# Attention scores of three attention stages: key and query parts placed by GpSimd, causal zeros by selects, value weights joined ahead

## The chip, the cores and the metric

One Trainium2 chip, 8 cores. A batch of four sequences is computed, one to each pair of cores; both cores of a pair do the same work, and every core holds all weights. No core talks to another. The metric is the device time in microseconds of the slowest core for one execution.

## The reference, cut to what matters

Each core takes one sequence of 512 tokens with 128 features through seven stages. Shown are the parts that the change touches.

```python
def _mla(h, Wq, Wdkv, Wuk, Wuv, Wo):            # stages mla1, mla2: 16 heads of 8, causal
    q = (h @ Wq); c = h @ Wdkv; k = c @ Wuk; v = c @ Wuv
    scores = einsum('bqhd,bkhd->bhqk', q, k) / sqrt(hd)
    scores = where(tril, scores, -1e9)
    a = softmax(scores, axis=-1)
    return einsum('bhqk,bkhd->bqhd', a, v).reshape(B, S, D) @ Wo
def _L0_attn_ref(x, w_qkv, w_proj, b_proj):     # stage att: 16 heads of 8, not causal
    attn = softmax(q * scale @ k^T, axis=-1)
    return (attn @ v) @ w_proj + b_proj
def _L1_ffn_ref(X, Wr, Wqkv, Wo):               # stages mosa1, mosa2: each of 8 experts takes its 64 best tokens
    topk_vals, topk_I = top_k(sigmoid(X @ Wr^T), 64)
    Q, K, V = split(Xg @ Wqkv[e]); Q, K rotated by position
    A = softmax(where(I_q >= I_k, Q K^T / sqrt(128), -inf))
    Xpre = ((A @ V) * topk_vals) @ Wo[e]        # scattered back and added
x = x + 0.5 * ffn(layernorm(x))     # mla1, then moe1 (8 experts, top 2)
x = x + attn(layernorm(x))          # att
x = x + 0.5 * ffn(layernorm(x))     # mla2, moe2
x = x + 0.5 * mosa(layernorm(x))    # mosa1
x = x + additive(layernorm(x))      # additive, 4 layers
x = x + 0.5 * mosa(layernorm(x))    # mosa2
```

## The kernel before, in words

The stages run one behind another, with all engines meeting between them (`enter` and `leave`): setup 0 to 4.3 us, mla1 to 73, moe1 to 107, att to 181, mla2 to 243, moe2 to 277, mosa1 to 322, additive to 410, mosa2 to the end. Everything stays in SBUF; weights come by DMA in setup and mla1, the additive ones in moe2.

An attention is one function, `attention` (L345 on), for both kinds. It works on head pairs, 8 of them, in four quads of two pairs. Queries and keys are kept as sums of bfloat16 parts: each head has a slot of 64 columns (`q_parts`, `k_parts`) with parts of its 8 features in columns 0 to 47 and, on the query side, three parts of the negated row maximum in columns 48 to 50, which meet a -1 on the key side. So one bfloat16 matmul over 64 rows gives score minus maximum. `place` (L673) writes these columns: two casts, two copies that write three parts each, two subtractions, two copies; VectorE does it for heads 0 to 3 and then for heads 4 to 15.

For a head pair p the work goes through these steps:

- turn_max: TensorE turns query and key parts (8 transposes, L781) into the two halves of bank 0; ScalarE copies the queries (L597, `qT_max`) and the keys of either head (L603, `kT`).
- max: for each tile of 128 queries and each head, a matmul over the keys (L807) into a ring of three banks, and VectorE's row maximum (L714 with a mask added in the causal stages, L717 without). In a causal stage tile t has 128 (t+1) keys.
- max_rows: GpSimd splits the maxima into three bfloat16 parts and puts them in their columns (L533 to L542, six small operations).
- turn_q: TensorE turns the queries again, now with maxima, into the query half of bank 0, and VectorE copies them (L723, `qT`).
- score: matmuls keys by queries (L827) into a ring of three banks (4, 5, 6); ScalarE takes the exponential (L614) to `probs`. In a causal stage there are six rounds a pair, four of 512 and two of 256 columns, and the block on the diagonal gets a second matmul that adds a mask of -1e30 (L830, identity times `mask_kq`), eight a pair.
- av: for each quad and key tile, probabilities times values with a column of ones (L842), for the sums; then ScalarE copies (av_out), TensorE turns (o), VectorE divides (o_out).

The order is written by a list of due times, `timed` (L458): a pair's eight max matmuls take eight units, scores begin 13.8 units behind the pair's first, turn_q stands at 10.9. Every engine runs through the same sorted list and does its own part of each step, in order, so a step that waits holds what is queued behind it on its engine. `wait_x_free` (L489) makes a turn into bank 0 wait for the copies of the turn before, whichever kind that was. TensorE also issues matmuls of zeros into an unused bank (`keep_clock`, L133) where it would be idle: 8 behind the first turn of each attention, 4 ahead of the first turn_q.

Behind the steps of a causal stage GpSimd computes `y`, the normed x that the stage's output is added to (L553, L556), and VectorE adds the projection (L748). In mla1 GpSimd also makes the masks and clears `v_ones` ahead of the steps (`make_masks`, `MlaFold.pool`).

In a mosa stage, behind the softmax, TensorE multiplies values by probabilities (L1618) into `avT`, ScalarE and VectorE copy it (L1369, L1475), TensorE multiplies by the output weights (L1629), ScalarE and VectorE scale by the softmax sums (L1376, L1479), and the scatter matmuls follow (L1639). In mosa1 rows of the additive stage's weights (`fold_rows` 3) stand between L1618 and L1629.

The expert stages begin with 8 matmuls of zeros, while VectorE and GpSimd work out the norm.

## Time and profile before

| what | us |
|---|---|
| runs shown (2), median | 457.75 and 472.58, 465.16 |
| profiled execution, its own time | 458.28 |
| its span on the slowest core (core 3) | 456.5 |
| spans of all cores | 453.2 to 456.5 |
| TensorE busy, share of the span | 414.7, 91% |
| VectorE | 286.0, 63% |
| ScalarE | 229.8, 50% |
| GpSimd | 121.6, 27% |

Engine names in the rows: PE is TensorE (PEld its weight loads), DVE VectorE, ACT ScalarE, POOL GpSimd. A line of a timeline has the start, the duration, engine, source line, operation, what it writes and reads, the count of merged instructions, and in brackets the idle time of the engine before it and what ended it. Ends of matmuls are modelled, and merged instructions overlap, so that a start-to-start distance tells more of TensorE's pace than a duration.

### The profile page before, as it was taken

The page shows a single profiled execution, that of the slowest core. Times are in us where ns is not written, and L with a number is a line of the kernel's source. Part 1 is how long each engine was busy: PE and PEld are TensorE (multiplying, and loading weights), DVE is VectorE, ACT ScalarE, POOL GpSimd, SP SyncE. Part 2 cuts the span into 40 slices and gives each one's busy share as a digit, 9 for nine tenths or more (in the row PEclk, how much of TensorE's full clock was granted, in tenths as well). Part 3 has the DMA queues.
Part 4 walks back from the last instruction along what each step waited for, and adds up shares of the span by engine and source line. Part 5 has one row for each costly group of instructions (what it writes and reads, how often), then busy time and mean ns, then how long its engine had stood idle before and what let it go on. Part 6 is the DMA issues. An engine that isn't in the chain of part 4 may idle for free.

```text
span 456.5 us, 9097 instructions; the slowest of 8 cores (453.2 to 456.5 us)
## 1 busy us (share of the span) xinstructions
PE 414.7 (91%) x3159; PEld 259.9 (57%) x3159; DVE 286.0 (63%) x1089; ACT 229.8 (50%) x504; POOL 121.6 (27%) x310
## 2 busy tenths in 40 slices
PE   8978888999899999989889999999899999897796
PEld 3544445677333323545445777776687878573275
DVE  5867734338988852867735238953758585828842
ACT  2677763426499864677663334333263636251121
POOL 4221151621011130111141004401535263527000
PEclk9999999999999999999999999999999999989999
DMA  5750000000000000000000971000000000000000
GB/s 118 192 156 3 2 1 0 1 1 2 0 2 0 2 1 1 0 2 2 1 2 3 232 191 40 0 3 1 2 2 0 1 2 0 2 0 1 0 3 24
DMA packets 13949, 11.40 MB, mean 25 GB/s; under 512 B 1288, under 2 KB 12880, under 8 KB 13904
## 3 DMA queue, kind: packets, MB, share of 16 engines
q1 hardware_dynamic: 13216, 10.50, 8.8%
q8 instruction: 25, 0.41, 0.4%
q10 hardware_dynamic: 688, 0.33, 0.3%
q14 instruction: 20, 0.16, 0.1%
HBM read 10.56 MB, written 0.26 MB: 24 GB/s over the span
## 4 chain that ended last, share of the span: by engine, by line
PE 59%; DVE 22%; issue 7%; ACT 6%; POOL 5%; DMA 1%; DVEq 0%; POOLq 0%; ACTq 0%
PE bank L1157 6%; PE bank L842 6%; PE bank L133 5%; PE bank L1142 5%; PE bank L781 3%; PE bank L2420 3%; DVE masked L714 3%; PE bank L827 3%; PE bank L2454 3%; DVE att_rowmax L717 3%; PE bank L807 3%; DVE mosa_work L1419 3%; DVE mosa_best L1417 2%; PE bank L2380 2%; PE bank L1639 2%
## 5 line engine op out<-in xcount | busy, mean ns | idle before, releaser
L714 DVE CUSTOM_DVE_ANT_0 masked<-bank,mask_wide 128x128 bf16<-128x128 f32 (+3 forms) x128 | 57.3, 487 | 23.8 <-PE bank L807 22.9
L133 PE MATMUL bank<-blank 128*128 128x512 bf16 x245 | 64.9, 383 | 4.1 <-DVE mosa_work L1419 3.3
L614 ACT ACTIVATE mla_probs<-bank 128x512 f32<-128x512 f32 (+1 forms) x96 | 48.0, 530 | 24.6 <-PE bank L830 23.3
L717 DVE TENSOR_REDUCE att_rowmax<-bank 128x1 f32<-128x512 f32 x64 | 40.6, 683 | 8.1 <-PE bank L807 8.1
L614 ACT ACTIVATE att_probs<-bank 128x512 f32<-128x512 f32 x64 | 35.0, 614 | 11.2 <-PE bank L827 11.0
L133 PEld LDWEIGHTS bank<-blank 128*128 128x128 bf16 x245 | 22.4, 101 | 26.1 <-DVE mosa_work L1419 7.3
L807 PE MATMUL bank<-attn_kT,mla_qT_max 128*128 128x128 bf16 (+3 forms) x128 | 34.4, 301 | 2.3 <-DVE mla_rowmax L714 1.4
L1157 PEld LDWEIGHTS bank<-expert_w,moe_hidden 128*128 128x128 f32 x256 | 30.6, 192 | 7.8 <-issue 5.7
L827 PE MATMUL bank<-mla_qT,attn_kT 128*128 128x512 bf16 (+3 forms) x128 | 33.5, 300 | 0.0
L1038 ACT ACTIVATE moe_hidden<-bank 128x512 f32<-128x512 f32 x32 | 17.2, 596 | 30.0 <-PE bank L1142 29.9
L1095 DVE SCALAR_TENSOR_TENSOR y<-bank,moe_gates,y 128x128 f32<-128x128 f32 x48 | 13.5, 344 | 28.9 <-PE bank L1157 28.9
L1157 PE MATMUL bank<-expert_w,moe_hidden 128*128 128x128 f32 x256 | 31.0, 276 | 0.4 <-ACT moe_hidden L1038 0.4
L781 PE MATMUL bank<-identb,attn_q_parts 128*128 128x128 bf16 x192 | 18.8, 220 | 13.0 <-POOL attn_q_parts L542 9.9
L1142 PE MATMUL bank<-moe_hT,expert_w 128*128 128x512 f32 x64 | 29.9, 595 | 0.0
L781 PEld LDWEIGHTS bank<-identb,attn_q_parts 128*128 128x128 bf16 x192 | 12.1, 97 | 28.7 <-POOL attn_q_parts L542 19.4
L603 ACT COPY attn_kT<-bank 64x512 bf16<-64x512 bf16 x48 | 27.8, 579 | 0.3
L807 PE MATMUL bank<-attn_kT,att_qT_max 128*128 128x512 bf16 x64 | 23.7, 381 | 1.9 <-DVE att_rowmax L717 1.6
L827 PE MATMUL bank<-att_qT,attn_kT 128*128 128x512 bf16 x64 | 23.9, 383 | 1.1 <-ACT att_probs L614 0.8
L830 PE MATMUL bank<-mask_kq,identb 128*128 128x128 bf16 x128 | 24.5, 219 | 0.0
L533 POOL CAST mla_nm_hi<-mla_rowmax 128x8 bf16<-128x8 f32 x16 | 3.0, 189 | 79.3 <-DVE mla_rowmax L714 79.3
L842 PE MATMUL bank<-mla_probs,attn_v_ones 128*32 128x512 f32 (+3 forms) x256 | 21.8, 441 | 0.0
L827 PEld LDWEIGHTS bank<-mla_qT,attn_kT 128*128 128x128 bf16 x128 | 12.5, 98 | 9.4 <-issue 2.9
(406 smaller groups left out, 866.0 us busy)
## 6 DMA issues: line engine op xcount, KB each, us to landing
mosa_w_qkv<-in_L_ffn_Wqkv SPq DMA_DIRECT2D x1, 1536.0 KB
expert_w<-in_L_ffn_w SPq DMA_DIRECT2D x1, 1024.0 KB, 9.3
add_wp<-in_L_attn_Wp SPq DMA_DIRECT2D x4, 256.0 KB, 6.9
add_w<-in_L_attn_W SPq DMA_DIRECT2D x4, 256.0 KB, 7.4
add_w<-in_L_attn_W SPq DMA_DIRECT2D x1, 1024.0 KB, 9.6
mosa_w_out<-in_L_ffn_Wo SPq DMA_DIRECT2D x1, 512.0 KB
add_wqk<-in_L_attn_Wq SPq DMA_DIRECT2D x1, 512.0 KB, 6.2
add_wqk<-in_L_attn_Wk SPq DMA_DIRECT2D x1, 512.0 KB, 6.9
```

Of the source, the lines that this page charges most:

```text
L133: pe.matmul(bank[:, :], k.blank[:, 0:P], k.blank[:, :], start=True, stop=True)
L603: ins = act.copy(kT[own, p % KEY_BUFS, i - 1, :], TK[own, :])
L614: act.activation(probs[:, g % 2, 2 * (p % 2) + j, at[kt]:at[kt] + w], S2[n % 3][:, 0:w], ACT.Exp).then_inc(probs_sb.sem, 1)
L714: dve.tensor_tensor_reduce(k.masked[:, n % 4, 0:keys(t)], S1[n % 3][:, 0:keys(t)], k.mask_wide[:, N - keys(t):N], 1.0, NEG, ALU.add, ALU.m ...
L717: dve.tensor_reduce(row, S1[n % 3][:, 0:keys(t)], AX.X, ALU.max).then_inc(max_read.sem, 1)
L781: ins = pe.transpose(dst[:, P * t:P * t + P], parts[:, t, 2 * p:2 * p + 2, :].rearrange("p h s -> p (h s)"), k.identb[:, :])
L807: ins = pe.matmul(S1[n % 3][:, 0:keys(t)], qT_max[:, p % QUERY_BUFS, P * t:P * t + P], kT[:, p % KEY_BUFS, j, 0:keys(t)], start=True, stop ...
L827: ins = pe.matmul(out[:, col:col + w], kT[:, p % KEY_BUFS, j, P * kt:P * kt + P], qT[:, buf, p % 2, q_from(kt):N], start=True, stop=not ca ...
L830: ins = pe.matmul(out[:, col:col + P], k.identb[:, :], k.mask_kq[:, :], start=False, stop=True)
L842: ins = pe.matmul(AV[32 * j:32 * j + 32, q_from(kt):N], v_ones[:, kt, 4 * g + j, :], probs[:, g % 2, j, at[kt]:at[kt] + w], start=kt == ke ...
L1142: ins = pe.matmul(hid_bank(e, c)[:, :], w1[:, e, P * c:P * c + P], hT[:, :], start=True, stop=True)
L1157: ins = pe.matmul(dst, hidden[:, e % 2, c, P * t:P * t + P], w2[:, e, c, :], start=c == 0, stop=c == CH - 1)
```

## The change

- `place` works on quads and on a given engine. VectorE places quad 0 only. GpSimd places quad 1 ahead of its steps, once quad 0 is placed, quad 2 behind the maxima of pair 0, and quad 3 behind those of pair 1 (due 7.2 units in).
- For pair 0, the keys are turned into bank 4, and VectorE copies them, one head at a time; ScalarE copies only the queries. The fillers behind the turn are 2 instead of 8. Pair 3's turn is due at 14.5 instead of 13.7.
- `max_rows` writes the parts straight to their columns: four operations instead of six.
- Causal stages only: the tiles of the maxima go from the widest to the narrowest (`max_tile`). The queries with maxima are turned into the next bank of the score ring, in place of bank 0 (`s2_bank`, `wait_s2_free`). The mask matmuls on the diagonal are gone; GpSimd sets zeros in the probabilities by an affine select for each round, and the value matmuls wait for that, due 3.0 units (2.0 in the last quad) behind instead of 2.3 (1.5).
- `mask_kq` is gone; `v_ones` is cleared in the setup.
- Experts' value weights: in moe1 TensorE turns the 8 value blocks (128x128, f32) where the 8 fillers were, and ScalarE copies them (2 copies of 512 columns); in moe2 it multiplies them by the output weights, and ScalarE copies the products over the value part of `w_qkv`, again two copies. In the mosa stages the value matmuls then give V Wo, and the probabilities multiply it directly: the 16 small matmuls of L1618 and both copies of `avT` are gone. `fold_rows` 3 comes behind the projection in mosa1.

```diff
+        FIRST_TK = bank[4][:, 0:256].bitcast(BF16)
...
+        def max_tile(i):
+            return NT - 1 - i if causal else i
...
-            timed.append((max(first - 10.3, -2 + 4.5 * p), ("turn_max", p)))
-            timed += [(max(first - 9.3, -1 + 4.5 * p) + 0.8 * i, ("turn_max_out", p, i)) for i in range(3)]
-            timed += [(first + 2 * t + j, ("max", p, t, j)) for t in range(NT) for j in range(2)]
-            timed += [(first + 7.1, ("max_rows", p)), (first + 10.9, ("turn_q", p)), (first + 11.9, ("turn_q_out", p))]
+            turning = 14.5 if p == 3 else max(first - 10.3, -2 + 4.5 * p)
+            timed.append((turning, ("turn_max", p)))
+            timed += [(turning + 1 + 0.8 * i, ("turn_max_out", p, i)) for i in range(3)]
+            timed += [(first + 2 * i + j, ("max", p, i, j)) for i in range(NT) for j in range(2)]
+            timed += [(first + 7.1, ("max_rows", p)), (first + 10.9, ("turn_q", p)), (first + (11.9 if p else 10.95), ("turn_q_out", p))]
+            if p < len(HEAD_GROUPS) - 2:
+                timed.append((first + 7.2, ("place", p + 2)))
             timed += [(first + START + r * 8 / R, ("score", p, r)) for r in range(R)]
+            timed += [(first + START + (r + 1) * 8 / R, ("select", p, r)) for r in range(R)]
         for g in range(QUADS):
             last = 8 * (2 * g + 1) + START
             ends = [last + (r + 1) * 8 / R for kt in key_order
                     for r in range(R) if (1, kt) in [c[:2] for c in rounds[r]]]
             final = g == QUADS - 1
-            timed += [(e + (1.5 if final else 2.3), ("av", g, kt)) for e, kt in zip(ends, key_order)]
+            behind = 2.0 if final and causal else 1.5 if final else 3.0 if causal else 2.3
+            timed += [(e + behind, ("av", g, kt)) for e, kt in zip(ends, key_order)]
...
+        in_x = ("x_turned", "turn_max") if causal else ("x_turned", "turn_max", "turn_q")
+        in_s2 = [s for s in steps if s[0] == "score" or causal and s[0] == "turn_q"]
+        place_s2 = {s: i for i, s in enumerate(in_s2)}
...
+                if at[0] == 0:
+                    eng.wait_ge(first_q, 1)
+                else:
+                    eng.wait_ge(k_sb.sem, k_sb(0, at[0]))
...
+        def place(eng, i):
+            hs = HEAD_GROUPS[i]
...
+            eng.tensor_copy(slot(q_parts, 1), heads(rest, 0))
+            eng.tensor_copy(slot(k_parts, 3), heads(rest, 1)).then_inc(split[i], 1)
+            eng.tensor_copy(slots(k_parts, 0), thrice(hi, 1))
+            eng.tensor_copy(slots(q_parts, 2), thrice(hi, 0))
+            eng.wait_ge(split[i], 1)
+            eng.tensor_tensor(slot(q_parts, 0), heads(rest, 0), slot(q_parts, 1), ALU.subtract)
+            eng.tensor_tensor(slot(k_parts, 4), heads(rest, 1), slot(k_parts, 3), ALU.subtract)
+            eng.tensor_copy(slot(k_parts, 5), slot(k_parts, 3))
+            eng.tensor_copy(slot(q_parts, 5), slot(q_parts, 1)).then_inc(parts_placed[i], 1)
+        def s2_bank(*step):
+            return S2[place_s2[step] % 3]
+        def wait_s2_free(eng, *step):
+            i = place_s2[step] - 3
+            if i < 0:
+                return
+            was = in_s2[i]
+            if was[0] == "turn_q":
+                eng.wait_ge(q_sb.sem, q_sb(0, was[1] + 1))
+            else:
+                eng.wait_ge(probs_sb.sem, probs_sb(0, R * was[1] + was[2] + 1))
+        def turned_queries(p):
+            return s2_bank("turn_q", p)[:, 0:256].bitcast(BF16) if causal else XQ
...
-                    pool.tensor_copy(nm_hi[:, hs, :], rowmax[:, hs, :]).then_inc(max_part.sem, 1)
+                    pool.tensor_copy(rows(0), rowmax[:, hs, :]).then_inc(max_part.sem, 1)
                     pool.wait_ge(max_part.sem, max_part(b, 3 * p + 1))
-                    pool.tensor_tensor(nm_rest[:, hs, :], rowmax[:, hs, :], nm_hi[:, hs, :],
-                                       ALU.subtract).then_inc(max_part.sem, 1)
-                    pool.tensor_copy(rows(0), nm_hi[:, hs, :])
-                    wait_apart(max_part, max_part(b, 3 * p + 2))
-                    pool.tensor_copy(nm_mid[:, hs, :], nm_rest[:, hs, :]).then_inc(max_part.sem, 1)
+                    pool.tensor_tensor(nm_rest[:, hs, :], rowmax[:, hs, :], rows(0), ALU.subtract).then_inc(max_part.sem, 1)
+                    pool.wait_ge(max_part.sem, max_part(b, 3 * p + 2))
+                    pool.tensor_copy(rows(1), nm_rest[:, hs, :]).then_inc(max_part.sem, 1)
-                    pool.tensor_tensor(rows(2), nm_rest[:, hs, :], nm_mid[:, hs, :], ALU.subtract)
-                    pool.tensor_copy(rows(1), nm_mid[:, hs, :]).then_inc(max_rows.sem, 1)
+                    pool.tensor_tensor(rows(2), nm_rest[:, hs, :], rows(1), ALU.subtract).then_inc(max_rows.sem, 1)
+                def select_step(b, p, r):
+                    n, g = R * p + r, p // 2
+                    kts = [c[1] for c in rounds[r]]
+                    own = probs[:, g % 2, 2 * (p % 2) + rounds[r][0][0], :]
+                    blocks = own.rearrange("p (b c) -> p b c", c=P)
+                    first, last = at[kts[0]] // P, at[kts[-1]] // P
+                    own = blocks[:, first:last + 1:max(last - first, 1), :]
+                    pool.wait_ge(probs_sb.sem, probs_sb(b, n + 1))
+                    pool.affine_select(out=own, in_=own, compare_op=ALU.is_ge, fill=0.0, base=0,
+                                       pattern=[[0, len(kts)], [1, P]], channel_multiplier=-1).then_inc(causal_sb.sem, 1)
                 if fold:
                     make_masks(pool, k)
-                    fold.pool(pool)
-                run(pool, {"max_rows": max_rows_step})
+                pool.wait_ge(parts_placed[0], 1)
+                place(pool, 1)
+                run(pool, {"max_rows": max_rows_step, "place": lambda b, i: place(pool, i),
+                           **({"select": select_step} if causal else {})})
...
-                        act.copy(qT_max[:, p % QUERY_BUFS, :], TQ[:, :])
+                        ins = act.copy(qT_max[:, p % QUERY_BUFS, :], TQ[:, :])
+                        if p == 0:
+                            ins.then_inc(first_q, 1)
+                        return
+                    if p == 0:
                         return
                     if i == 1
...
+                place(dve, 0)
+                dve.wait_ge(turned_max.sem, 1)
+                for j in range(2):
+                    own = slice(SLOT * j, SLOT * j + SLOT)
+                    dve.tensor_copy(kT[own, 0, j, :], FIRST_TK[own, :]).then_inc(first_keys, 1)
...
-                    turn(TK, k_parts, p).then_inc(turned_max.sem, 1)
+                    turn(TK if p else FIRST_TK, k_parts, p).then_inc(turned_max.sem, 1)
                     if p == 0:
-                        keep_clock(pe, k, bank[6], 8)
-                def max_step(b, p, t, j):
-                    if p == 0 and t == 0 and j == 0:
+                        keep_clock(pe, k, bank[6], 2)
+                def max_step(b, p, i, j):
+                    n, t = 8 * p + 2 * i + j, max_tile(i)
+                    if n == 0:
                         pe.wait_ge(rest_sb.sem, rest_sb(b, NT))
                         pe.wait_ge(v_sb.sem, v_sb(b, NT))
-                    if t == 0 and j == 0:
-                        pe.wait_ge(k_sb.sem, k_sb(b, p + 1))
-                    n = 8 * p + 2 * t + j
+                    if p == 0 and i == 0:
+                        pe.wait_ge(first_q, 1)
+                        pe.wait_ge(first_keys, j + 1)
+                    elif i == 0 and j == 0:
+                        pe.wait_ge(k_sb.sem, k_sb(b, p))
...
+                    if causal:
+                        wait_s2_free(pe, "turn_q", p)
+                    else:
+                        wait_x_free(pe, x_was)
+                    turn(turned_queries(p), q_parts, p).then_inc(turned_q.sem, 1)
                 def score_step(b, p, r):
-                    n, buf = R * p + r, (p // 2) % 2
+                    buf = (p // 2) % 2
                     if r == 0:
                         pe.wait_ge(q_sb.sem, q_sb(b, p + 1))
-                    if n >= 3:
-                        pe.wait_ge(probs_sb.sem, probs_sb(b, n - 2))
+                    wait_s2_free(pe, "score", p, r)
                     for j, kt, col in rounds[r]:
                         w = N - q_from(kt)
-                        out = S2[n % 3]
+                        out = s2_bank("score", p, r)
                         ins = pe.matmul(out[:, col:col + w], kT[:, p % KEY_BUFS, j, P * kt:P * kt + P],
-                                        qT[:, buf, p % 2, q_from(kt):N], start=True, stop=not causal)
-                        if causal:
-                            ins = pe.matmul(out[:, col:col + P], k.identb[:, :], k.mask_kq[:, :],
-                                            start=False, stop=True)
+                                        qT[:, buf, p % 2, q_from(kt):N], start=True, stop=True)
                     ins.then_inc(score_ps.sem, 1)
                 def av_step(b, g, kt):
                     done = max(r for r in range(R) if kt in [c[1] for c in rounds[r]])
-                    pe.wait_ge(probs_sb.sem, probs_sb(b, R * (2 * g + 1) + done + 1))
+                    ready = causal_sb if causal else probs_sb
+                    pe.wait_ge(ready.sem, ready(b, R * (2 * g + 1) + done + 1))
...
+def turn_values(pe, k, banks):
+    for g in range(2):
+        for i in range(VALUE_GROUP):
+            ins = pe.transpose(banks[g][:, D * i:D * i + D], k.w_qkv[:, VALUE_GROUP * g + i, 2 * D:3 * D], k.ident[:, :])
+        ins.then_inc(k.values_ps, 1)
+def join_values(pe, k, banks):
+    for g in range(2):
+        for i in range(VALUE_GROUP):
+            e = VALUE_GROUP * g + i
+            ins = pe.matmul(banks[g][:, D * i:D * i + D], k.w_vT[:, e, :], k.w_out[:, e, :], start=True, stop=True)
+        ins.then_inc(k.values_ps, 1)
...
-                keep_clock(pe, k, bank[7], 8)
+                if name == "moe1":
+                    turn_values(pe, k, VALUES)
+                else:
+                    join_values(pe, k, VALUES)
...
-                for i in range(PAIRS):
-                    for e2 in range(2):
-                        rows = slice(MK * e2, MK * e2 + MK)
-                        ins = pe.matmul(AVT[e2][:, MK * i:MK * i + MK], v[rows, i, :], probsT[rows, i, :],
-                                        start=True, stop=True)
-                        if i == PAIRS - 1:
-                            ins.then_inc(s_aps, 1)
-                if make_rot:
-                    fold_rows(pe, k, SCORES[0], 3)
-                pe.wait_ge(s_asb, 2)
                 pe.wait_ge(s_scatter, PAIRS)
                 for e in range(E):
                     i, half = e // 2, slice(MK * (e % 2), MK * (e % 2) + MK)
                     h, at = i // (PAIRS // 2), D * (i % (PAIRS // 2))
-                    ins = pe.matmul(PRE[h][half, at:at + D], avT[:, e % 2, i, :], w_out[:, e, :], start=True, stop=True)
+                    ins = pe.matmul(PRE[h][half, at:at + D], probsT[half, i, :], v[half, i, :], start=True, stop=True)
                     if at and e % 2:
                         ins.then_inc(s_pps, 1)
-                keep_clock(pe, k, AVT[0], 3)
+                if make_rot:
+                    fold_rows(pe, k, SCORES[0], 3)
+                    keep_clock(pe, k, bank[6], 1)
+                else:
+                    keep_clock(pe, k, bank[6], 3)
```

## Rows read from the trace of the kernel before

**Rows 1.** The page's first line: span and instructions of the slowest core.

```profile
span 456.5 us, 9097 instructions; the slowest of 8 cores (453.2 to 456.5 us)
```

**Rows 2.** Windows, mla1: us; PE, PEld, DVE, ACT, POOL busy; PEclk, DMA share, GB/s.

```profile
25.00:60.00 35.00, 30.60 (x303) 17.18 (x300) 24.59 (x108) 26.01 (x54) 6.59 (x36) 1.00 0.12 33
```

**Rows 3.** Waits of 25 to 60 us: total us, times, longest us.

```profile
PEld bank L781 <- POOL attn_q_parts L542: 6.9, 6, 1.4
```

**Rows 4.** Timeline of mla1, GpSimd: start us, us, engine, line, operation [idle before].

```profile
21.80 0.19 POOL L533 CAST mla_nm_hi<-mla_rowmax 128x8 bf16<-128x8 f32 x1 [8.46 <-DVE mla_rowmax L714]
...
61.58 0.19 POOL L533 CAST mla_nm_hi<-mla_rowmax 128x8 bf16<-128x8 f32 x1 [4.33 <-DVE mla_rowmax L714]
```

**Rows 5.** Timeline of one head pair of mla2, all engines.

```profile
201.70 0.60 ACT L614 ACTIVATE mla_probs<-bank 128x512 f32<-128x512 f32 x1 [0.88 <-PE bank L830]
...
202.53 0.69 DVE L714 CUSTOM_DVE_ANT_0 masked<-bank,mask_wide 128x512 bf16<-128x512 f32 x1
...
203.14 0.28 DVE L714 CUSTOM_DVE_ANT_0 masked<-bank,mask_wide 128x128 bf16<-128x128 f32 x1
...
203.39 0.19 POOL L533 CAST mla_nm_hi<-mla_rowmax 128x8 bf16<-128x8 f32 x1 [4.05 <-DVE mla_rowmax L714]
...
203.60 0.42 DVE L714 CUSTOM_DVE_ANT_0 masked<-bank,mask_wide 128x256 bf16<-128x256 f32 x1
...
204.34 1.79 ACT L614 ACTIVATE mla_probs<-bank 128x512 f32<-128x512 f32 x4
...
204.72 0.40 PE L781 MATMUL bank<-identb,attn_q_parts 128*128 128x128 bf16 x4 [0.15 <-POOL attn_q_parts L542]
...
204.95 0.27 PE L807 MATMUL bank<-attn_kT,mla_qT_max 128*128 128x256 bf16 x1
...
205.26 0.42 DVE L714 CUSTOM_DVE_ANT_0 masked<-bank,mask_wide 128x256 bf16<-128x256 f32 x1 [1.22 <-PE bank L807]
```

**Rows 6.** Timeline of mla1's start, all engines.

```profile
16.20 0.59 ACT L597 COPY mla_qT_max<-bank 128x512 bf16<-128x512 bf16 x1 [1.19 <-PE bank L781]
...
18.26 0.29 DVE L714 CUSTOM_DVE_ANT_0 masked<-bank,mask_wide 128x128 bf16<-128x128 f32 x1 [0.43 <-PE bank L807]
...
25.43 0.60 ACT L614 ACTIVATE mla_probs<-bank 128x512 f32<-128x512 f32 x1 [2.47 <-PE bank L830]
```

**Rows 7.** Lines by form, GpSimd: count, busy us, mean ns of one.

```profile
L556 POOL TENSOR_SCALAR y<-x,mla_mv,mla_scale 128x128 f32<-128x128 f32 x8 | 6.3, 797 | 0.2
...
L537 POOL COPY attn_q_parts<-mla_nm_hi 128x8 bf16<-128x8 bf16 x16 | 3.5, 217 | 0.0
...
L553 POOL TENSOR_TENSOR mla_scale<-mla_var,mla_half 128x4 f32<-128x4 f32 x2 | 2.0, 1018 | 0.0
...
L1323 POOL TENSOR_TENSOR add_bpf_rows<-add_rows,add_bf_rows 128x128 f32<-128x128 f32 x4 | 1.6, 432 | 23.4 <-ACT add_rows L1918 23.4
...
L918 POOL TENSOR_SCALAR_AFFINE_SELECT select<-select 32x256 bf16<-32x256 bf16 x2 | 0.8, 408 | 0.1
...
L274 POOL TENSOR_SCALAR_AFFINE_SELECT mask_wide<-mask_wide 128x128 f32<-128x128 f32 x1 | 0.3, 292 | 0.1
```

**Rows 8.** Timeline of mla1's end: last exponentials, first addition to y.

```profile
66.90 0.66 ACT L614 ACTIVATE mla_probs<-bank 128x256 f32<-128x256 f32 x2 [0.45 <-PE bank L830]
...
72.12 0.80 DVE L748 TENSOR_TENSOR y<-bank,y 128x256 f32<-128x256 f32 x2 [1.79 <-PE bank L880]
```

**Rows 9.** Timeline of mosa2, TensorE.

```profile
445.97 1.11 PE L1618 MATMUL bank<-mosa_probsT,mosa_v 64*128 64x64 f32 x16
...
447.60 1.09 PE L1629 MATMUL bank<-mosa_w_out,mosa_avT 128*64 128x128 f32 x16 [0.52 <-DVE mosa_avT L1475]
```

**Rows 10.** Timeline of moe2's start, ScalarE.

```profile
246.10 1.06 ACT L1029 ACTIVATE moe_hT<-bank,g 128x256 f32<-128x256 f32 x2 [4.29 <-PE bank L1129]
```

**Rows 11.** Windows: the additive stage near 402 us, columns as in rows 2.

```profile
398.00:402.00 4.00, 2.46 (x10) 1.74 (x11) 2.15 (x9) 1.74 (x4) 2.31 (x4) 0.89 0.00 0
402.00:406.00 4.00, 4.00 (x16) 3.33 (x15) 0.00 (x0) 2.78 (x7) 1.18 (x2) 0.68 0.00 0
```

107 lines of the change are left out of this document (47 added, 60 removed).

## The prediction, made before the change was run

> **What bounds the kernel now.** I read the page first: the profiled execution spans 456.5 us on the slowest core and took 458.28 us by its own time, so 1.8 us lie around the span [rows 1]. The two runs shown are 457.75 and 472.58 us, median 465.16; the profiled one stands 1.5% below that median and beside the faster run, and all sums here are made against 458.28. A measurement of this kernel can tell about 2% (9.2 us) from no change.
>
> The table of windows gives the middle of mla1, the first of two causal attentions [rows 2]. No engine is full there: of 35 us TensorE is busy 30.6 by modelled ends, ScalarE 26.0, VectorE 24.6, GpSimd 6.6. So a chain across engines sets the pace. The table of waits for that stretch names it [rows 3]: TensorE's weight loads waited 6.9 us for GpSimd's rows of maxima at the turning of the queries (L781). The pace of a head pair is the distance between GpSimd's starts on the maxima [rows 4]: 21.80 to 61.58 us is 39.8 us for 7 pairs, 5.68 each. mla2 runs the same program on other weights and is taken at the same pace.
>
> The timeline of one pair of mla2 shows the mechanism [rows 5]. VectorE ends pair p's last maxima, and GpSimd starts at 203.39; TensorE can turn the queries at 204.72, issues the next max matmul at 204.95, and VectorE resumes at 205.26: 1.87 us. Three max matmuls of the next pair stand ahead of the turning, but they are the narrow ones (128, 128, 256 keys), which VectorE ends early, so it idles 1.22 us in each pair.
>
> **The change part by part.**
>
> Reversed order of the causal maxima. Now 512, 512 and 384 keys stand ahead of the turning. One 512 takes 0.61 us from its start to the next one's (202.53 to 203.14 [rows 5]); with 384 at some 0.48 the cover is 1.70 us. GpSimd's chain loses two of its six operations, copies of 0.22 each (L537 [rows 7]), which overlap a little and leave strided writes to the others: 0.3 us, so the chain is 1.57 and VectorE's idle time of 1.22 is covered. What is late next? VectorE needs 24.59/35 x 5.68 = 4.0 us a pair [rows 2]. TensorE: 5.68 less 6.9/6.2 = 1.1 of waiting is 4.6, less the eight masks. A mask has the shape of a turn, 128x128, and four of these issue in 0.23 us (204.72 to 204.95 [rows 5]): 0.057 each, 0.45 a pair, which leaves 4.15. ScalarE: 201.70 to 204.34 + 1.79 = 206.13 is 4.43 us without a gap [rows 5], plus a 0.47 us copy of outputs each second pair: 4.66. So ScalarE becomes the floor, 4.66 us, and the ceiling is today's 5.68. TensorE does 30.6 of 35 today where it is nearly the bound, and such interlocked engines do not reach their floor; 4.66/0.93 gives 5.0, my value, nearer to the floor because the idle time has one cause and its cover is larger than it. Gain: 7 x 0.68 = 4.8 us in each causal stage. The ends are 0 and 7 x 1.0 = 7.1.
>
> Queries in the score ring. Turning the queries no longer shares bank 0 with the next pair's turn, which removes TensorE's wait for VectorE's copy. It takes one of three score banks for a moment, so the scores behind it wait for an exponential two back instead of three. ScalarE needs 1.79/4 = 0.45 us for each [rows 5] and a score is ready about 0.4 us after issue; two banks just feed it. Counted in the 5.0; if they don't feed it, 0.2 to 0.4 us a pair comes back.
>
> First pair. Today TensorE's turns end, ScalarE copies queries at 16.20 (0.59 us) and then the two key halves, and VectorE sees its first scores at 18.26 [rows 6]. Now VectorE copies the keys beside ScalarE, done at about 17.0, and the query copy ends at 16.79; the first max matmul starts there, is 512 wide (0.38 us), and VectorE starts at 17.25: 1.0 us earlier in each of the three attentions. This needs VectorE free at 16.2, which it is, since heads 4 to 15 go to GpSimd. The maxima of pair 0 then end 1.2 us earlier in the causal stages. Six filler matmuls (of 8) go with it; they lay beside ScalarE's copies and cost nothing. For the non-causal att, bounded between 1.0 (this start) and 2.3 (what the first exponential gains, from 25.43 to about 23.1, as query copy and turn no longer wait on each other), I take 1.5, since the body there keeps its order.
>
> Placing on GpSimd. One quad is two casts, two copies of 384, two subtractions and two copies of 128 elements. From GpSimd's rows [rows 7]: an operation with one input takes 0.29 on 128 elements and 0.41 on 256 (selects; so about 0.50 on 384, and copies and casts taken the same), a subtraction of 128 takes 0.43: 3.1 us. First quad: from about 15.3 (the first turn's start, 0.9 us ahead of 16.20) to 18.4, needed by pair 2's turn near 19.5: hidden. Second: right behind the maxima of pair 0, before those of pair 1, 5 us later: hidden. Third: 3.1 us behind the maxima of pair 1, then five selects of pair 0 that have piled up, 2.1 us, then the maxima of pair 2: 1.0 + 3.1 + 2.1 = 6.2 against 5.0. So these come about 1.2 us late, once in each causal stage; I charge 1.0. Without cover (all three quads on the path) it would be 9 us a stage.
>
> Selects. Four of 128x128 at 0.29 and two of 256 columns at 0.41 [rows 7]: 2.0 us a pair, with GpSimd's maxima 3.0 of 5.0. They stand between exponential and value matmul, which are placed later (3.0 steps for 2.3); only at the end does one show. Bounds for a select: 0.29 (same operation) to 0.80 (the f32 GpSimd row of y, also 128x128, with two operations); I take 0.29, being the same operation.
>
> End of the causal stages. Behind the last maxima 0.5 us go (shorter chain, no masks). Then the last select, 0.3. And GpSimd's base y (four operations of 0.80, L556, behind a power of 1.02, L553 [rows 7]) lay under the last scores; now it stands behind the last select. Last exponential at T = 67.56, select T+0.4, a weight scale of some 0.5, power 1.0, four y 3.2: T+5.1. VectorE adds it at T+4.56 today (72.12 [rows 8]), T+4.86 with the select. Cost 0.3 + 0.3 = 0.6 us in mla1, 0.4 in mla2, where the weight scale is missing.
>
> Sum of a causal stage: mla1 1.2 + 4.8 - 1.0 + 0.5 - 0.6 = 4.9; mla2 5.1.
>
> Joined value weights. In mosa2 the matmuls from 445.97 (L1618), the two copies of avT and the wait to 447.60 vanish; the projection starts where L1618 did: 1.6 us [rows 9]. In mosa1 the rows of the additive weights (fold_rows 3) stand between the two; they now run behind the projection but ahead of ScalarE's scaling, so only part is won. Ends 0 and 1.6, I take the middle, 0.8. The joining in the expert stages takes the place of filler matmuls (8 turns; 8 products in 16 instructions, 1.8 us for 1.7) and adds two ScalarE copies of 512 columns (0.6 each, as an exponential) to a ScalarE idle for 4.29 us there [rows 10]; the second copy may end 0.1 us late: -0.1.
>
> The clearing of v_ones moves to the setup, where all wait for x from memory: 0, and 0.2 if that cover fails.
>
> Sum: 4.9 + 5.1 + 1.5 + 1.6 + 0.8 - 0.1 = 13.8 us; 458.28 - 13.8 = 444.5 us.
>
> **The rivals.**
>
> A. The loop stays tied. ScalarE, the ring of two banks and the value matmuls, each a block in TensorE's order, keep the pair at 5.4 to 5.6; the idle time covered on VectorE reappears on score matmuls. For it: ScalarE is idle a quarter of the stretch with three banks [rows 2]. Against it: that idle time follows the chain above (0.88 us ahead of 201.70 [rows 5]). At 5.5 the gain is 14 x 0.18 = 2.5 instead of 9.6: 451.6 us.
>
> B. TensorE's clock. With the fillers and masks gone TensorE is thin at each attention's start. The rows show what can follow: in the additive stage TensorE is busy 2.46 of 4 us, and then the granted clock is 0.68 over 4 us, in part at 1.2 of 2.4 GHz [rows 11]; that is 4 x 0.32 = 1.3 us lost. At 1.3 us in three attentions, the time is 448.4. Against it: pair 0 ran at full clock before, with the same few matmuls. The Trainium skill ("TensorE: Matmul & The Clock Gate", Part 1: The HAM clock gate) has idleness bring the clock down; by that rule the removed fillers are a risk, and the row at 402 agrees.
>
> C. GpSimd takes the chain (slower). Its queue is in order, and the maxima of the next pair stand behind the selects. If a select costs 0.80 for 128 columns, eight blocks are 6.4, with the maxima 7.3 us a pair: GpSimd is the bound, at 1.6 us a pair over today, 14 x 1.6 = 22 us, less the 6 won elsewhere: 474 us. It decides from where selects and maxima exceed 5.68, a block of 0.6. The same end comes if VectorE, reading its mask, blocks GpSimd: +2 us a pair. Against the latter, the maximum over 256 keys took 0.42 us both beside GpSimd's operations (203.60) and alone (205.26) [rows 5]. The Trainium skill ("SBUF — State Buffer", Who interferes with whom) says that a VectorE instruction with one SBUF input doesn't contend with GpSimd; the rows agree.
>
> D. The edits do nothing measurable, as the ends are set by arrival elsewhere: 457.
>
> **How the numbers follow.** Forecast, a pair at 4.7 to 5.3 us: chance 0.62. A 0.21, B 0.08, C 0.06, D 0.03. The forecast's own ends: 14 x 0.3 = 4.2 us either way and att's 0.8, 440 to 449.5. With A and B within, and the floor of 4.66 with no late placing (2 us more) at the low end, the range is 437 to 454. Faster by over 2% (below 449.1) holds for nearly the whole forecast and half of B: 0.66; within 2%: 0.28 (A, D, the other half of B); slower: 0.06 (C). The predicted time is 444.5.
>
> **What would show it.** Right: GpSimd's starts on the maxima 5.0 us apart, first at 20.6; VectorE's gap of 1.22 gone and ScalarE busy over 90% in the middle; selects of 0.29 and 0.41; first exponential near 23.1; one late start at pair 2; a wait for y (L556) ahead of the last additions; L1629's successor 1.6 us earlier in mosa2. Wrong: a pace over 5.4, selects or placings much dearer than their rows, or a granted clock below 1 in the first 5 us of an attention.

## The result, and the profile after

The changed kernel takes 455.16 us (median of 11 runs, 450.01 to 455.44) beside 465.76 for the kernel before (10 runs, 457.75 to 503.01). The ratio is 0.991, 95% interval 0.9875 to 0.9946, so 0.5% to 1.3% faster. 444.5 us was forecast, with a range of 437 to 454: the direction was right, the size was not, and the time is outside the range. Five of the ten runs of the kernel before took 472 us or more, a slower state that single executions of either kernel can be in, in which some cores pass some 160 us at a granted clock of 0.81; the ratio leaves such executions out, and every duration below is read on a core without that clock.

The profiled execution took 455.14 us. Its page opens with this line (before: [rows 1]), and the view of the cores gives each core's span and granted clock:

```profile
span 453.3 us, 8813 instructions; the slowest of 8 cores (444.8 to 453.3 us)
```

```profile
core: us from the first to the last instruction, mean granted TensorE clock
core 0: 444.8 us, clock 1.000
...
core 2: 453.3 us, clock 0.985
core 3: 446.2 us, clock 0.996
```

The reader is to see two different results. Before, the cores ended within 453.2 to 456.5; core 4, which ran at the upper clock level from some 6 us to its last stage, ended at 453.2. After, such a core (core 0) ends at 444.8, which is 8.4 us earlier, but the slowest gains only 3.2. The metric is the slowest core. (The mean clock alone doesn't find such a core; the last part says why.)

**The loop.** GpSimd's starts on the maxima in mla1, core 3 (before: [rows 4]):

```profile
18.68 0.22 POOL L586 CAST attn_q_parts<-mla_rowmax 128x8 bf16<-128x8 f32 x1 [3.04 <-DVE mla_rowmax L759]
22.60 0.22 POOL L586 CAST attn_q_parts<-mla_rowmax 128x8 bf16<-128x8 f32 x1 [0.23 <-DVE mla_rowmax L759]
27.96 0.22 POOL L586 CAST attn_q_parts<-mla_rowmax 128x8 bf16<-128x8 f32 x1
34.15 0.22 POOL L586 CAST attn_q_parts<-mla_rowmax 128x8 bf16<-128x8 f32 x1 [1.72 <-DVE mla_rowmax L759]
39.15 0.22 POOL L586 CAST attn_q_parts<-mla_rowmax 128x8 bf16<-128x8 f32 x1 [0.88 <-DVE mla_rowmax L759]
45.70 0.22 POOL L586 CAST attn_q_parts<-mla_rowmax 128x8 bf16<-128x8 f32 x1 [1.72 <-DVE mla_rowmax L759]
...
55.89 0.22 POOL L586 CAST attn_q_parts<-mla_rowmax 128x8 bf16<-128x8 f32 x1 [1.27 <-DVE mla_rowmax L759]
```

37.2 us for 7 pairs is 5.32 each, for 5.68 before and 5.0 forecast. Moreover the distances alternate: 5.0 and 6.55. The windows from start to start (columns as in [rows 2]) show the two kinds of pair, and the waits of 22 to 57 us (before: [rows 3]) who waits:

```profile
34.15:39.15 5.00, 4.64 (x44) 2.79 (x43) 4.47 (x20) 4.48 (x10) 2.69 (x10) 1.00 0.00 0
39.15:45.70 6.55, 5.13 (x52) 2.30 (x50) 3.85 (x18) 4.84 (x11) 2.69 (x11) 1.00 0.02 4
```

```profile
DVE masked L759 <- PE bank L855: 8.1, 15, 1.3
ACT mla_probs L682 <- PE bank L877: 7.3, 12, 0.9
...
PEld bank L877 <- ACT mla_probs L682: 4.7, 7, 1.1
PEld bank L826 <- POOL attn_q_parts L592: 4.0, 4, 1.3
```

The weight loads' wait for GpSimd fell from 6.9 us to 4.0, and beside it stand 4.7 us in which TensorE waits for ScalarE to free a score bank. The timeline of the long pair shows what these cost:

```profile
39.75 1.17 ACT L671 COPY attn_kT<-bank 64x512 bf16<-64x512 bf16 x2
...
40.94 1.36 ACT L682 ACTIVATE mla_probs<-bank 128x512 f32<-128x512 f32 x3
...
41.60 0.28 PE L877 MATMUL bank<-mla_qT,attn_kT 128*128 128x256 bf16 x1 [0.72 <-ACT mla_probs L682]
...
41.81 1.07 PE L890 MATMUL bank<-mla_probs,attn_v_ones 128*32 128x512 f32 x8
...
42.81 0.28 PE L855 MATMUL bank<-attn_kT,mla_qT_max 128*128 128x256 bf16 x1
...
43.13 0.42 DVE L759 CUSTOM_DVE_ANT_0 masked<-bank,mask_wide 128x256 bf16<-128x256 f32 x1 [1.32 <-PE bank L855]
```

ScalarE copies keys until 40.92; so its exponentials come late; so a score waits 0.72 us for a bank; behind it in TensorE's order stand the value matmuls (1.07), then the max matmul that VectorE has waited 1.32 us for. VectorE's idle time of 1.22 that was to go ([rows 5]) is gone from its place and stands here.

**The clock.** Windows of core 2 at moe1's start:

```profile
74.00:76.00 2.00, 1.71 (x11) 1.42 (x10) 0.24 (x2) 0.95 (x2) 0.00 (x0) 0.79 0.03 8
76.00:78.00 2.00, 2.00 (x4) 0.99 (x5) 1.25 (x13) 0.59 (x2) 0.00 (x0) 0.50 0.00 0
...
80.00:82.00 2.00, 2.00 (x3) 0.74 (x3) 0.00 (x0) 1.05 (x2) 0.00 (x0) 0.51 0.00 0
```

The granted clock is 0.50, the lower level (1.2 of 2.4 GHz), and moe1 takes 36.6 us there for 33.9. Cores 1, 4 and 7 show the same at 72 to 78 (35.1 us), cores 2 and 4 again in moe2 (35.4 us). No core of before has such a window in an expert stage. What TensorE did ahead of it (before, core 3; then after, core 2):

```profile
73.58 1.89 PE L133 MATMUL bank<-blank 128*128 128x512 bf16 x8
75.36 0.44 PE L1129 MATMUL bank<-ident,moe_h 128*128 128x128 f32 x2
```

```profile
71.53 1.07 PE L987 MATMUL bank<-ident,mosa_w_qkv 128*128 128x128 f32 x8
73.63 0.44 PE L1213 MATMUL bank<-ident,moe_h 128*128 128x128 f32 x2 [1.03 <-DVE moe_h L1138]
```

Where fillers ran until h came, TensorE now turns the value blocks and then stands idle for 1.03 us. All eight cores have this idle time, and four of them the drop.

### The profile page after: what moved, and what is told of

Read it like the earlier page. It is cut to its first block, busy times and chain, and to the rows that moved or that the text cites. A ratio compares the mean times of both kernels' runs of the same rounds, so it can differ in the third digit from the quotient of the medians.

```text
span 453.3 us, 8813 instructions; the slowest of 8 cores (444.8 to 453.3 us)
## 1 busy us (share of the span) xinstructions
PE 402.2 (89%) x2950; PEld 251.1 (55%) x2987; DVE 280.9 (62%) x1069; ACT 228.1 (50%) x500; POOL 168.6 (37%) x428
## 4 chain that ended last, share of the span: by engine, by line
PE 58%; DVE 20%; ACT 11%; issue 4%; POOL 4%; DMA 1%; POOLq 1%; DVEq 0%; another core or an unknown queue 0%; ACTq 0%
PE bank L1226 7%; PE bank L890 6%; PE bank L1241 6%; PE bank L877 4%; DVE att_rowmax L762 4%; PE bank L2494 4%; PE bank L133 3%; ACT mla_probs L682 3%; PE bank L855 3%; PE bank L2528 3%; DVE mosa_work L1501 3%; DVE mosa_best L1499 2%; ACT attn_kT L671 2%; PE bank L826 2%; DVE masked L759 2%
## 5 line engine op out<-in xcount | busy, mean ns | idle before, releaser
L759 DVE CUSTOM_DVE_ANT_0 masked<-bank,mask_wide 128x512 bf16<-128x512 f32 (+3 forms) x128 | 57.4, 488 | 18.4 <-PE bank L855 17.2
L133 PE MATMUL bank<-blank 128*128 128x512 bf16 x190 | 52.3, 383 | 6.2 <-DVE mosa_work L1501 3.3
L682 ACT ACTIVATE att_probs<-bank 128x512 f32<-128x512 f32 x64 | 35.1, 613 | 11.1 <-PE bank L877 10.4
L855 PE MATMUL bank<-attn_kT,mla_qT_max 128*128 128x512 bf16 (+3 forms) x127 | 35.5, 301 | 3.6 <-DVE mla_rowmax L759 1.6
L603 POOL TENSOR_SCALAR_AFFINE_SELECT mla_probs<-mla_probs 128x128 f32<-128x128 f32 (+1 forms) x96 | 30.1, 333 | 16.9 <-ACT mla_probs L682 15.9
L1226 PE MATMUL bank<-moe_hT,expert_w 128*128 128x512 f32 x64 | 34.5, 674 | 0.0
L877 PE MATMUL bank<-mla_qT,attn_kT 128*128 128x128 bf16 (+3 forms) x118 | 28.2, 294 | 5.7 <-ACT mla_probs L682 5.2
L133 PEld LDWEIGHTS bank<-blank 128*128 128x128 bf16 x209 | 18.9, 102 | 22.3 <-DVE mosa_work L1501 7.3
L671 ACT COPY attn_kT<-bank 64x512 bf16<-64x512 bf16 x42 | 24.3, 578 | 0.3
L890 PE MATMUL bank<-mla_probs,attn_v_ones 128*32 128x512 f32 (+3 forms) x256 | 22.2, 442 | 0.9 <-POOL mla_probs L603 0.9
L877 PE MATMUL bank<-att_qT,attn_kT 128*128 128x512 bf16 x60 | 22.3, 383 | 0.6 <-ACT att_probs L682 0.3
L855 PEld LDWEIGHTS bank<-attn_kT,mla_qT_max 128*128 128x128 bf16 x128 | 12.2, 97 | 18.6 <-issue 8.8
```

The lines of the kernel that those rows point to most:

```text
L133: pe.matmul(bank[:, :], k.blank[:, 0:P], k.blank[:, :], start=True, stop=True)
L603: pool.affine_select(out=own, in_=own, compare_op=ALU.is_ge, fill=0.0, base=0, pattern=[[0, len(kts)], [1, P]], channel_multiplier=-1).the ...
L671: ins = act.copy(kT[own, p % KEY_BUFS, i - 1, :], TK[own, :])
L682: act.activation(probs[:, g % 2, 2 * (p % 2) + j, at[kt]:at[kt] + w], s2_bank("score", p, r)[:, 0:w], ACT.Exp).then_inc(probs_sb.sem, 1)
L759: dve.tensor_tensor_reduce(k.masked[:, n % 4, 0:keys(t)], S1[n % 3][:, 0:keys(t)], k.mask_wide[:, N - keys(t):N], 1.0, NEG, ALU.add, ALU.m ...
L855: ins = pe.matmul(S1[n % 3][:, 0:keys(t)], qT_max[:, p % QUERY_BUFS, P * t:P * t + P], kT[:, p % KEY_BUFS, j, 0:keys(t)], start=True, stop ...
```

## The experiments

The measure below is mla2's duration, since mla1 also carries a lottery at the program's start (last part). It is 62.7 us before and 60.2 after, on every core. "Pace" is a seventh of the distance from first to last of GpSimd's starts in mla2: 5.63 before, 5.32 after. "Two middle pairs" are the fourth and fifth of the seven distances in mla2: 11.55 after.

**Fillers at the expert stages**, alone and with two more in the setup:

```diff
                     join_values(pe, k, VALUES)
+                keep_clock(pe, k, bank[5], 5)
```

> The changed kernel with five filler matmuls behind the turned or joined value weights at the start of both expert stages. Theory 1 (TensorE is left idle there since the fillers went, and the granted clock falls on some cores): the windows at 72-78 and 240-250 us go back to a granted clock of 1.0 on every core, the first eight up matmuls (L1226 before the insertion) take 3.7 us on every core instead of 6.6 on core 2, the slowest core ends 2.5 to 3.9 us earlier, ratio to the kernel before 0.982 to 0.986 instead of 0.991. Rival (the drops at the expert stages come from the end of the attention ahead of them, or would strike elsewhere): the windows stay below 1.0 on three or more cores and the ratio stays at 0.990 to 0.992. If the fillers themselves delay the transposes of h, the clean cores lose up to 0.4 us a stage.

Measured: no core has a window at 0.5 in either expert stage. Core 0, 76 to 78 us:

```profile
76.00:78.00 2.00, 2.00 (x6) 0.92 (x6) 1.51 (x16) 0.88 (x2) 0.00 (x0) 1.00 0.00 0
```

moe1 is 33.9 us on the cores not at 0.81, moe2 34.2 to 34.3, so the fillers cost 0.1 there. Whole times without a core at 0.81 are 451.61 and 451.69 us, the slowest cores 449.9 and 450.0. The kernel before has no such run on this chip; on others its runs took 457.8 to 459.7 us and those of the changed kernel 454.2 to 455.8, but for one of 450.0. So 1.3 to 1.8% less than before is an estimate across chips. Theory 1 holds so far. In the profiled run the cores that began at the lower clock level (last part) end at 448.7 and 449.8, the others at 444.1 and 447.5.

> The changed kernel with the five fillers at the start of both expert stages and eight fillers for six in the setup, while x comes from memory. Theory 5 (some cores pass the first stage's start at the lower of the two clock levels, because x came a few tenths of a us later and TensorE was idle in between; that costs 4 us there and no other core): no core has a first stage over 64.5 us, for 67.0 on half of the cores, and the slowest core of a run without disturbance ends at 447 us or less, ratio to the kernel before 0.978 or less. Rival (what decides is elsewhere, at the start of the chip's power-up): half of the cores still take 67 us, and the ratio is that of the expert fillers alone.

Every core was now at the upper level by 7.7 us (fillers at 0.38 us, not 0.63), but all eight then passed 12 to 172 us at 0.81 and took 462.2 or more. The 64.5 us and the ratio were missed (mla1 66.4 to 67.1), and the setup's two fillers were dropped. Theory 5's reason falls too: over all other profiles the first matmul on x starts at 4.43 to 5.38 us on the 94 cores whose second filler behind it is short (0.38 or 0.39 us), and at 4.43 to 5.38 on the 58 where it is longer, so the arrival of x doesn't decide. What the 0.81 goes with is in the last part; its cause stays open.

**The same clock from the other side**: the kernel before without its eight fillers (L1125), which also leaves the attentions as they were.

> The kernel before with the eight filler matmuls at the start of both expert stages taken out, and nothing else. Theory 1 (these fillers alone kept the granted clock up there): windows of the expert stages' first 10 us with a granted clock of 0.5 show on some of the cores that pass the first stage undisturbed, in both expert stages, and such an expert stage takes 35 to 37 us for 33.9. Rival (the thinner end of the changed attention, with masks gone and a wait for y, brings the clock down): no such window, 33.9 on all those cores.

```profile
246.00:248.00 2.00, 1.96 (x10) 1.72 (x10) 0.00 (x0) 0.90 (x2) 0.00 (x0) 0.64 0.04 9
248.00:250.00 2.00, 2.00 (x5) 0.97 (x5) 1.27 (x13) 0.61 (x2) 0.00 (x0) 0.50 0.19 13
250.00:252.00 2.00, 2.00 (x4) 0.97 (x3) 1.34 (x9) 0.95 (x2) 0.00 (x0) 0.50 0.80 264
252.00:254.00 2.00, 2.00 (x4) 0.73 (x4) 0.00 (x0) 1.03 (x2) 0.00 (x0) 0.65 1.06 352
```

That is core 1; all eight cores show it in both stages, moe1 35.0 to 36.2 and moe2 36.7 us (35.1 on core 7). Ratio 1.0095, interval 1.007 to 1.0119. With the expert fillers above this shows the cause from both sides: fillers at this place hold the clock, and the changed attention isn't needed for the drop. The changed kernel once more, on another chip:

> The changed kernel, unchanged. Theory 1 (the expert stages' start is thin without fillers): windows with a granted clock of 0.5 at 72 to 82 and 240 to 250 us on at least three cores, which the two kernels above, with fillers, don't show. Its causal stages: mla2 60.2 us, two pairs 11.54.

Four cores with 0.5 at moe1's start (three asked for), but only core 2 in moe2. mla2 60.2 to 60.3, two middle pairs 11.55, ratio 0.9914 (0.9882 to 0.9946): the first result again.

**What the order of the maxima is worth.** `max_tile` returns i again:

> The changed kernel with the causal maxima in the old order, narrow tiles first (128, 128, 256 keys ahead of the turning), everything else as changed. The prediction's theory (the reversed order is what covers VectorE's wait for the turning): the distance of GpSimd's starts on the maxima goes from 5.32 back to 5.6 to 5.8 us, 2 to 3.5 us a causal stage. Rival (the loop is tied by the in-order TensorE between ScalarE and the value blocks, whatever the order of the maxima): it stays within 0.1 of 5.32.

On three cores mla2 passes at full clock: the pace is 5.73, as expected, and mla2 63.0 us. On the other five the granted clock falls to 0.5 inside mla2 (core 0 at 224 to 228 us); on four of these the last distance grows from 5.97 to some 7.5 and mla2 to 64.6. So the reversed order carries 2.8 us of the stage, 4.4 with the drop, and the stage gained 2.5 in all; without it the other edits lose.

**Queries back in bank 0; masks back, selects gone:**

```diff
-        in_s2 = [s for s in steps if s[0] == "score" or causal and s[0] == "turn_q"]
+        in_s2 = [s for s in steps if s[0] == "score"]
```

> The changed kernel with the turned queries of the causal stages back in bank 0, as in the kernel before; everything else as changed. Theory 2 (the score ring with a turned pair of queries in it is what holds the loop: two banks for the scores): the distance of GpSimd's starts on the maxima falls from 5.32 us to 5.0 or less, ScalarE is busy over 29 of 35 us in the middle of mla1, the time falls by 14 x 0.3 = 4 us, ratio 0.982. Rival a (the value matmuls, four in a block ahead of the max matmuls, hold it): the distance stays within 0.1 of 5.32. Rival b (the ring was worth having): the distance grows by up to 0.3 us, since the next pair's turning waits for VectorE's copy of the queries; ratio 0.995 to 1.0.

> The changed kernel with the causal zeros made as before, by a mask matmul on each score block, and no selects on GpSimd; the order of the steps is kept. Theory (the masks are 0.45 us of TensorE a pair and TensorE is not the bound; the selects lie beside other work): the pace changes by less than 0.1 us a pair, the tail of each attention gains 0.3 to 0.6 us, the late third placing is less late; the time is within 2 us of the changed kernel. Rival (selects between exponential and value matmul, or in GpSimd's queue ahead of the maxima, hold the loop): the pace falls to 5.0 or less and the time by 4 us or more. Rival (TensorE's order is what holds the loop, so that each instruction in it counts): the pace grows by 0.45 to 5.75, time 6 us up.

Queries in bank 0: pace 5.44, mla2 60.9 to 61.0 at full clock. The two middle pairs are even shorter (11.36 for 11.55), but the first three distances are longer (4.28, 5.76, 6.50 for 3.97, 5.36, 6.20). So rival b: the ring was worth 0.7 us. On three cores a drop to 0.5 near 200 us lengthens the second distance further (mla2 61.2 to 61.4). Masks: pace 5.46, mla2 60.5. The pace loses 0.14 and the end wins most of it back; from GpSimd's first start to the end of mla1 it is 49.4 us with either. Each is small; neither holds the loop.

**The order on TensorE**: values spread (four matmuls of a block 0.6 steps apart, in all attentions), values early (2.3 for 3.0), scores late (+0.8), scores early (13.2 for 13.8, with the even blocks below).

> The changed kernel with the four value matmuls of a block no longer issued together but 0.6 steps apart, with max and score matmuls between them, in all three attentions. Theory 3 (a block of four, 1.07 us, stands ahead of the next max matmul while VectorE has nothing to read): VectorE's waits of 0.9 to 1.3 us for such a matmul shrink to 0.3 or less, two in each period of two pairs, so that a pair takes 5.32 less 0.3 to 0.5 = 4.8 to 5.0 us; the time falls by 4 to 6 us, ratio 0.978 to 0.983. Rival (the scores' banks or ScalarE hold the loop): the pace stays within 0.1 of 5.32 and the waits move to the scores.

> The changed kernel with the value blocks of the causal stages due 2.3 steps behind their scores, as before, for 3.0. Theory 3 (a value block, 1.07 us, stands ahead of a max matmul or a score that is ready): the order decides, and the pace moves by at least 0.1 us either way; if TensorE then waits for the selects as well, it gets worse, 5.5 to 5.7. Rival (the place of the value blocks is not what holds the loop): within 0.05 of 5.32.

> The changed kernel with every score, and with it selects and value blocks, 0.8 steps later in TensorE's order of the causal stages, so that ScalarE's key copies (1.17 us) are over when TensorE comes to the score that needs a bank. Theory 4 (TensorE is in order, stands 0.7 to 1.0 us at a score whose bank ScalarE has not read, and the max matmuls behind it are ready): the waits of L877 for ScalarE shrink from 4.7 us in 35 to under 2.5 and the pace falls to 5.1 or less. Rival (the pace is a loop through ScalarE, not the order): it stays at 5.3 or grows, because the exponentials start later.

Values early: pace 5.48, mla2 61.5. Scores late: the waits of the scores for ScalarE grow to 5.0 to 5.4 us (4.7; under 2.5 was expected), the pace is 5.36, and mla2 is 63.1, nearly all of it behind the last start (14.1 us for 11.5); theory 4 falls. Values spread was my worst miss: 76.2 us for mla2 and 99.5 for att (72.6). Two rows of that trace tell why:

```profile
33.71 1.05 PE L890 MATMUL bank<-mla_probs,attn_v_ones 128*32 128x512 f32 x2
...
35.51 1.06 PE L890 MATMUL bank<-mla_probs,attn_v_ones 128*32 128x384 f32 x8
```

One head's matmul (two entries of the trace) takes 1.05 us alone for 512 columns; eight entries issued together take 1.06 in this trace too, and in the changed kernel the eight of a block of four heads take 1.07 (41.81 above). The four heads write four groups of 32 partitions and run beside each other, if they are issued together. The Trainium skill ("TensorE: Matmul & The Clock Gate", Part 3: Packing small matmuls — row/col tiling) says so of outputs of 32 rows each in its own column group; the rows agree. Splitting a block costs up to 1 us for each head; moving it whole doesn't.

```diff
-            timed += [(e + behind, ("av", g, kt)) for e, kt in zip(ends, key_order)]
+            later = (0, 0, 2.7, 2.4) if causal and not final else (0, 0, 0, 0)
+            timed += [(e + behind + l, ("av", g, kt)) for e, kt, l in zip(ends, key_order, later)]
```

> The changed kernel with the expert fillers and with two of each four value blocks of the causal stages moved 2.7 and 2.4 steps back, so that two blocks fall between one pair's maxima and the next and two between the next, for one and three now (0.64 and 2.14 us of TensorE); the copy and turning of the outputs move with them. Theory 6 (the pairs of 6.55 us are those with three value blocks, where the in-order TensorE has more to do than ScalarE and VectorE give it time for, and those of 5.0 us are the predicted ones): the alternation of 5.0 and 6.5 goes, two pairs take 10.4 to 11.0 us for 11.54, a causal stage is 1.5 to 4 us shorter than 60.2. Rival (the loop is tied in several places, and each order gives about the same): two pairs stay at 11.3 to 11.8.

> As the kernel with evenly placed value blocks, and every score, select and value block of the causal stages 0.6 steps earlier in TensorE's order, which puts more of the previous pair's scores ahead of the turning of the queries. Theory 6: the turning no longer stands 0.7 to 1.0 us at GpSimd's maxima with scores behind it; the waits of L826 for GpSimd fall under 2.5 us in 35, a stage ends 0.5 to 1.5 us earlier by the shorter tail alone. Rival (ScalarE is now what lets scores through, and TensorE waits for it instead): the waits of the scores for ScalarE grow by what the others lose, and the stage keeps its time within 0.5 us.

Even blocks: pace 5.20, two middle pairs 11.24, but mla2 60.1: what the middle wins, the end takes back (12.3 us from the last start for 11.5). The rival holds for the stage. Scores early: mla2 62.3. None of these five orders shortens the stage by more than 0.1 us. Whether a better one exists stays open.

**Whose work holds the loop?** One engine's work changed at a time, with the order kept: only 256 of 512 key columns copied by ScalarE, an extra VectorE copy, three of four value blocks left out. The first and the third leave a part of the result out. All three have the expert fillers.

> The changed kernel with the expert fillers; ScalarE copies only the first 256 of 512 keys of each head of pairs 1 to 7 in the causal stages (the rest of the keys stays what it was, so part of the scores is left out of the result). ScalarE has about 0.4 us a pair less to do. If ScalarE holds the loop, mla2 falls from 60.2 by 7 x 0.4 = 2.8 us or more, to 57.4. If TensorE or VectorE holds it, by under 1 us.

> The changed kernel with the expert fillers; VectorE has one more copy of 256 columns, to a buffer that nobody reads, ahead of the last but one maximum of each pair in the causal stages. If VectorE's amount of work holds the loop, mla2 grows from 60.2 by 8 times the copy's duration (0.3 us: 2.4 us). If it has slack, by under 0.8 us.

> The changed kernel with the expert fillers; in the causal stages only the first of the four value blocks of heads 0 to 11 is computed, the other three are left out. TensorE has 2.1 us less in each second pair. If TensorE's in-order work holds the pairs of 6.55 us, two pairs take 10.0 to 10.4 us for 11.54 and mla2 falls by 3 us or more. If ScalarE and the ring of banks hold it, two pairs stay at 11.2 or more.

| work changed, per two pairs | two middle pairs (11.55) | pace (5.32) | mla2 (60.2) |
|---|---|---|---|
| ScalarE: 4 copies at 0.37 for 0.58 us, -0.85 | 10.69 | 5.10 | 58.6 |
| VectorE: 2 copies of 0.29, +0.58 | 11.54 | 5.33 | 60.4 |
| TensorE: three of four value blocks out, -1.3 (its busy time in mla1 9.77 to 8.43) | 11.07 | 5.08 | 58.5 |

In the middle the loop follows ScalarE one for one, VectorE not at all, TensorE by 0.5 of 1.3 (by 0.2 in two pairs of mla1: 11.34). ScalarE is busy 9.3 of 11.55 us: it does not fill the loop, but stands in it, with the key copies ahead of exponentials whose banks TensorE waits for. Over the whole stage, though, the two weigh the same: either change wins 1.6 to 1.7 us. So ScalarE sets the pace of the middle pairs, and TensorE's work counts beside it elsewhere. The numeric bounds set for ScalarE (57.4) and TensorE (57.2) were both missed by over 1 us.

**Moving that work.** VectorE, which has slack, copies the second head's keys behind ScalarE's query copy, from pair 1 on, alone and with even blocks; then from pair 3 on, with even blocks:

```diff
+                def second_keys(b, p, i):
+                    if not by_vector(p) or i < 2:
+                        return
+                    dve.wait_ge(q_copied.sem, p - 2)
...
+                    dve.tensor_copy(kT[own, p % KEY_BUFS, 1, :], TK[own, :]).then_inc(k_sb2.sem, 1)
```

> The changed kernel with the expert fillers; in the causal stages VectorE copies the keys of the second head of pairs 1 to 7, behind ScalarE's copy of the queries; ScalarE keeps the first head's. 0.58 us a pair leave ScalarE, 0.42 to 0.58 come to VectorE. If ScalarE's in-order chain holds the loop and VectorE has slack, two pairs take 11.54 less 0.8 to 1.16 = 10.4 to 10.7 us and mla2 57.5 to 58.7 for 60.2; ratio to the kernel before 0.975 to 0.980. Rival: VectorE's copy stands ahead of the maxima that GpSimd's chain waits for, and the stage gains under 0.5 us or loses.

> The same, with two of each four value blocks later, as in the kernel with evenly placed value blocks. With ScalarE relieved, TensorE's uneven pairs may be what is left: mla2 falls by a further 0.5 to 1.5 us below that of keys_by_vector. Rival: the even placing is worth 0.1 us here too.

From pair 1: two middle pairs 10.6 and 10.2, as expected, but GpSimd's first start came 0.6 us later in the stage, the first distance grew from 4.0 to 4.8 us, and four of eight cores of the first of the two showed a granted clock of 0.5 near 20 or 187 us, at an attention's start: the prediction's rival B. At full clock mla2 takes 60.1 and 59.9 us: missed, the rival holds for the start. Whole times 450.8 to 451.0 and 448.85.

> The changed kernel with the expert fillers, evenly placed value blocks, and VectorE copying the second head's keys of pairs 3 to 7 only, in the causal stages. If ScalarE's chain holds the middle: GpSimd's first three starts are those of the changed kernel (18.5, 22.4, 27.8 on a core that starts warm), two pairs then take 10.2 us for 11.54, mla1 and mla2 are 1.8 to 2.6 us shorter than 63.4 and 60.2, the slowest core ends near 446 us, ratio to the kernel before 0.967 to 0.975. Rival: VectorE's copies collide with the maxima at pair 3 as they did at pair 1, and the stage stays within 0.5 us of 60.2, ratio 0.98.

```profile
32.96 0.22 POOL L595 CAST attn_q_parts<-mla_rowmax 128x8 bf16<-128x8 f32 x1 [1.50 <-DVE mla_rowmax L770]
37.68 0.22 POOL L595 CAST attn_q_parts<-mla_rowmax 128x8 bf16<-128x8 f32 x1 [1.02 <-DVE mla_rowmax L770]
43.13 0.22 POOL L595 CAST attn_q_parts<-mla_rowmax 128x8 bf16<-128x8 f32 x1 [1.50 <-DVE mla_rowmax L770]
```

Two pairs take 10.17 us, the pace over mla2 is 4.95, mla2 58.4 and mla1 61.4: 1.8 and 2.0 us less, inside what was expected, with the first starts where they were. The cores not at 0.81 end at 440.1 to 445.7 us, those of the kernel before at 452.7 to 457.5 in the same comparison, the slowest 2.6% less. No run was without a core at 0.81, so the ratio of whole times was not measured; core by core it is the best of the versions that compute the whole result.

## Why the prediction missed

13.8 us were forecast. A core at full clock gained 8.4, the slowest core of the profiled runs 3.2. The 5.2 us between them are, to 0.2 us, 3.9 of the lower clock in the expert stages (2.7 in moe1, 1.2 in moe2) and 1.5 of the start: before, the slowest core came 1.6 us later through mla1 than the earliest, after it is 3.1. Stage by stage the full-clock core gained 3.3 us in mla1 and 2.5 in mla2 (4.9 and 5.1 forecast), 1.0 in att, 0.9 in mosa1, 1.7 in mosa2, and lost 0.3 in moe2 and 0.5 in the additive stage. With the 1.8 us around its span it would make a time of 446.6, inside the stated range; the slowest core's clock took the time out of it.

Two steps of the prediction failed: the pace of a head pair, 2.8 us short, and the fillers' exchange for the joined weights, put at -0.1, which cost the slowest core 3.9 us of clock and 0.3 more. Step by step, on cores at full clock up to 390 us (core 4 before, cores 0 and 3 after):

- **Pace of a head pair: failed.** 5.0 was put for 5.68 and 5.32 measured. Mechanism and direction were right (the order of the maxima covers GpSimd's chain), and the floor was rightly put on ScalarE (9.31 us in two pairs is 4.66 each), but "4.66/0.93 gives 5.0" took a busy share for a law: ScalarE was busy 81% of the loop, not 93%. With the late third placing, mla1 got 2.6 us and mla2 2.2, each for 3.8. Rival A described what came: the ring of two banks, ScalarE, and value matmuls as a block. It put 5.5.
- **First pair: mis-sized.** In mla2 GpSimd starts 0.8 us earlier in the stage for 1.2. In mla1 it is 1.5, but 0.7 of that is not the key copies: see the clearing below.
- **End of the stages: mis-sized.** 0.1 us lost was forecast for mla1 and 0.1 won for mla2; it is 0.8 lost (from the last start on the maxima to the stage's end 11.4, now 12.2) and 0.5 lost (11.0, now 11.5). The wait for the base y is there, as forecast: the projection's matmuls end at 67.01, the first half's some 0.5 us earlier, and VectorE starts both halves when y is there:

```profile
67.22 0.76 DVE L793 TENSOR_TENSOR y<-bank,y 128x256 f32<-128x256 f32 x2 [2.35 <-POOL y L620]
```

- **Selects and placings: right.** By form, GpSimd, 22 to 57 us, where five piled up behind the third placing at 26.50 as foreseen; a quad took 2.9 us for 3.1:

```profile
L603 POOL TENSOR_SCALAR_AFFINE_SELECT mla_probs<-mla_probs 128x128 f32<-128x128 f32 x25 | 7.1, 292 | 3.1 <-ACT mla_probs L682 2.9
L603 POOL TENSOR_SCALAR_AFFINE_SELECT mla_probs<-mla_probs 128x256 f32<-128x256 f32 x12 | 4.8, 407 | 3.8 <-ACT mla_probs L682 3.6
```

- **att** 1.0 for 1.5: mis-sized. **mosa1** 0.9 for 0.8, **mosa2** 1.7 for 1.6: from the copy of probsT to the scaling it was 442.12 to 445.13, now 436.73 to 438.05. Right.
- **Joined weights in the expert stages: failed, priced by the wrong thing.** They "take the place of filler matmuls" at 0.1 us. The same time on TensorE was not the same clock: eight transposes and then 1.03 us of idle time took the place of fillers that lasted until h came. That is 2.7 us in moe1 and 1.2 in moe2 on the slowest core; in moe2 every core loses 0.3 more. Rival B had the mechanism, but looked for it at the attentions' starts, where the changed kernel's profile doesn't show it; some of its variants do (queries in bank 0, narrow tiles first, keys by VectorE).
- **The additive stage: not in the sum.** It takes 86.6 us for 86.0 to 86.2 at full clock. Late in it, between 390 and 404 us, the granted clock falls to 0.5 on six of eight cores (88.0 to 88.3 us), before on two. The slowest core had this drop in both profiles, so the metric doesn't show it. No run tried why there are more of them.
- **The clearing of v_ones: put at 0, it was worth about 0.7 us of mla1.** Before, on core 4, GpSimd's clearing and VectorE's cast lay over each other:

```profile
10.86 1.81 POOL L312 MEMSET attn_v_ones<- 128x2048 f32 x1
```

```profile
11.51 1.24 DVE L689 CAST attn_q_parts<-mla_rest 128x128 bf16<-128x128 f32 x1
```

The same cast takes 0.23 us in the changed kernel (L527). The Trainium skill ("SBUF — State Buffer", Who interferes with whom) says that casts and copies of VectorE in a two-port mode and GpSimd block each other for a whole instruction. The rows agree; the prediction cited this section for one instruction and didn't ask it of the others. The 0.7 us came only to cores that start at the upper clock level. On the others the first turn began at 16.47 us before (core 1) and at 16.39 after (core 2), as TensorE's slow matmuls hid the clearing. So a start at the lower level now costs 3.2 us where it cost 2.5.

## What to carry to other kernels

Where several in-order engines sit in one loop, the engine to relieve need not be the busiest nor the one most waited for: change each one's work by a few tenths of a microsecond and see which the pace follows; in the middle of this loop it was a copy ahead of the exponentials, on an engine that was busy 81%. A filler matmul that is replaced by useful work of the same length must still cover the wait that follows it, on every core, since the slowest one is the time. And a gain on the median core is no gain until the cores' view says that the slowest has it too.

## What the runs showed of the hardware

- Four groups of 32 output partitions share TensorE's time: 1.05 us for one head, 1.07 for four.
- A core passes the program's first 14 us at either clock level, a lottery worth about 3 us. In the changed kernel's two profiles GpSimd's first start is at 18.4 to 18.8 us or at 21.5 to 22.2 (20.2 to 20.4 or 21.4 to 22.7 before). It is part of the slowest core's time in both kernels. What decides it was not found; the arrival of x doesn't (see the setup's fillers).
- The profile's clock column doesn't show this: on core 1 of before it reads 1.00 through the first 24 us, though the same fillers take 0.63 us there up to 9.8 us and 0.38 on core 4 from 6.8 us on. Three of the four cores of before with a mean clock of 1.000 are such cores (455.5 to 455.9 us). The duration of a known matmul tells the level.
- The 0.81 came on pairs of cores (0 and 1, 2 and 3, ...), never on one, and lasted some 160 us: 12 to 172 in 22 cases, 80 to 242 in one. In the 20 profiles there are 29 pairs of cores in which both are at the upper level by some 8 us, and 22 of these fell to 0.81 at 12 us; of the 51 pairs with a core at the lower level none did. The two more fillers in the setup put all four pairs among the 29, and all four fell, in that profile; in its five other runs too every core's mean clock was below 0.94. So ending the lottery was no gain there. No run tried the cause of this connection.
